# Two attention layers and two feed-forward layers on one core: float16 parts for the second stage's projections, and first loads issued one phase earlier

### Which function is being tuned?

```python
x = x + attn_a(layernorm(x))   # 16 heads of 16, causal, W_qkv and W_out
x = x + ffn(layernorm(x))      # x @ int4-simulated kernel + bias + (x @ a) @ b
x = x + attn_b(layernorm(x))   # 16 query heads, 4 key/value heads, rotated pairs, Wq, Wk, Wv, Wo
x = x + ffn(layernorm(x))      # the same weights again

# attn_b
q, k, v = x @ Wq, x @ Wk, x @ Wv
k, v = repeat each key/value head 4 times
q, k = _rope(q, cos, sin), _rope(k, cos, sin)     # r0 = x0*cos - x1*sin, r1 = x0*sin + x1*cos
p = softmax(q k^T / sqrt(256));  out = (p v) @ Wo
```

### What was edited?

The query, key and value weights of layer b are scaled in the weights phase and split into two float16 parts; the value columns are scaled by their norms, and the rows of the out weights by the inverse. In the second token stage the turned tile is split into two float16 parts too (ScalarE the high, VectorE the low one), and each projection is the sum of three float16 terms. The low parts of the rotated queries move from VectorE to GpSimd; that of the keys stays. The first loads of each later phase are issued at the end of the phase ahead, into buffers and semaphores that both share. The last broadcast of the reciprocals in each attention phase is issued as four loads.

```diff
 # weights phase: loads into q_b, kv_b; then
+                sp.dma_start(after["x"][:, :, :], x_in[0:BANK, :].rearrange("(p s) e -> p s e", s=SUB))\
+                    .then_inc(after["loaded"], 16)
...
+                pool.wait_ge(high, EC + 3)
+                nc.gpsimd.tensor_tensor(w["q_b"][1][:, :, :], q_b[:, :, :], w["q_b"][0][:, :, :], ALU.subtract)
+                nc.gpsimd.tensor_tensor(w["kv_b"][1][:, :, :], kv_b[:, :, :], w["kv_b"][0][:, :, :], ALU.subtract)
...
-                nc.vector.tensor_tensor(square_b[:, :, E:E + KB], w["kv_b"][:, :, 0:KB], w["kv_b"][:, :, 0:KB],
-                                        ALU.mult).then_inc(squared, 1)
+                dve.wait_ge(loaded, 16 * (3 + SUB))
+                for c in range(EC):
+                    four = kv_b[:, c, KB:].rearrange("p (g o d) -> p g o d", o=1, d=D).broadcast_to([P, NG, G, D])
+                    nc.vector.tensor_tensor(square_vb[:, c, :].rearrange("p (g j d) -> p g j d", g=NG, j=G), four, four,
+                                            ALU.mult)
+                nc.vector.tensor_tensor(square_b[:, :, E:], kv_b[:, :, :], kv_b[:, :, :], ALU.mult).then_inc(squared, 1)
...
 # first token stage, end of the load queue
+                for c in range(NC):
+                    sp.wait_ge(parts_stored[c], 16 * PARTS * (TILES - 1))
+                apart(sp, const["spare"])
+                load_operands(sp, after["q_ops"], after["k_ops"], q_scr, k_scr, 0, 0, False, after["loaded"])
...
 # second token stage: the same at its end, and
-            flip_q = two("flip_q", [P, EC, BANK])
+            flip_q = [[sb(f"flip_q{k}_{p}", [P, EC, BANK], F16) for p in range(PARTS)] for k in range(2)]
...
-                        for e in range(EC):
-                            mm = nc.tensor.matmul(proj[c % 2][:, :], W_OF[kind][:, e, at_c * P:(at_c + 1) * P],
-                                                  flip_q[k % 2][:, e, :], start=(e == 0), stop=(e == EC - 1))
+                        for wp, xp in TERMS:
+                            if c == 0 and xp == 1:
+                                pe.wait_ge(flip_q_low, t + 1)
+                            for e in range(EC):
+                                mm = nc.tensor.matmul(proj[c % 2][:, :], W_OF[kind][wp][:, e, at_c * P:(at_c + 1) * P],
+                                                      flip_q[k % 2][xp][:, e, :], start=((wp, xp, e) == (0, 0, 0)),
+                                                      stop=((wp, xp) == TERMS[-1] and e == EC - 1))
...
+                def low(c, t):
+                    pool.wait_ge(high_ready, NC * t + c + 1)
+                    nc.gpsimd.tensor_tensor(part[c][1][:, :], turned[c][:, :], part[c][0][:, :], ALU.subtract)\
+                        .then_inc(low_ready, 1)
...
                         nc.gpsimd.tensor_tensor(turned[c][0:rows, :], turned[c][0:rows, :], swapped[c][0:rows, :],
                                                 ALU.add).then_inc(turned_ready, 1)
+                        if c:
+                            low(c - 1, t)
...
                     if attend:
                         first_residual(*attend)
-                    if project and rotate:
-                        low(0, *rotate)
-                    if attend:
                         scale_and_offset("a", *attend)
-                    if project and rotate:
-                        low(1, *rotate)
+                    if project and to_q:
+                        low_flipped(*to_q)
                     if multiply:
                         second_residual(*multiply)
                     if project and rotate:
-                        low(2, *rotate)
+                        low(*rotate)
...
 # attention phases, end of the load queue
                 store(BATCH * NG - 2)
                 spread_recip(BATCH * NG - 1)
+                for k in range(2):
+                    sp.wait_ge(out_stored[k], 16 * (BATCH * NG // 2 - 1))
+                apart(sp, const["spare"])
+                load_rows(sp, after["att"], after["x"], out_scr, after["x_in"], 0, 0, after["loaded"])
                 store(BATCH * NG - 1)
...
+def load_rows(sp, att, x_tile, attended, x_in, r, k, loaded):
+
+    b, half, row = rows_of(4 * r + k, r, k)
+    for c in range(EC):
+        src = attended[bass.ds((b * NG + 2 * c) * P, 2 * P), half * BANK:(half + 1) * BANK]
+        sp.dma_start(att[:, c, :], src.rearrange("(h r) t -> h r t", r=2 * D)[:, 0:D, :]).then_inc(loaded, 16)
+    sp.dma_start(x_tile[:, :, :], x_in[bass.ds(row, BANK), :].rearrange("(s p) e -> p s e", p=P)).then_inc(loaded, 16)
```

More of the change, by code:

```diff
@@ L52 @@
 TINY = 1e-18
+TERMS = [(0, 0), (1, 0), (0, 1)]
 HIDDEN = -1.0e30
@@ L195, in _ @@
                                               start=(c == 0), stop=(c == EC - 1))
+                for f in range(EC):
+                    for c in range(EC):
+                        mm = nc.tensor.matmul(turned_v[:, EC + f:EC + f + 1], square_vb[:, c, f * P:(f + 1) * P],
+                                              ones[:, 0:1], start=(c == 0), stop=(c == EC - 1))
                 mm.then_inc(summed, 1)
@@ L294, in _ @@
                     twice = by_q_b[:, :, :, :].rearrange("p g j m -> p (g j m)").unsqueeze(2).broadcast_to([P, E // 2, 2])
-                    wide = w["q_b"][:, c, :].rearrange("p (m two) -> p m two", two=2)
+                    wide = q_b[:, c, :].rearrange("p (m two) -> p m two", two=2)
                     then(nc.vector.tensor_tensor(wide, wide, twice, ALU.mult))
                     twice = by_k_b[:, :].unsqueeze(2).broadcast_to([P, KB // 2, 2])
-                    wide = w["kv_b"][:, c, 0:KB].rearrange("p (m two) -> p m two", two=2)
+                    wide = kv_b[:, c, 0:KB].rearrange("p (m two) -> p m two", two=2)
                     then(nc.vector.tensor_tensor(wide, wide, twice, ALU.mult))
+                dve.wait_ge(rooted, 4)
+                then(nc.vector.tensor_scalar(norm_vb[:, :], norm_vb[:, :], TINY, None, ALU.max))
+                then(nc.vector.reciprocal(by_vb[:, :], norm_vb[:, :]))
+                then(nc.vector.tensor_scalar(by_vb[:, :], by_vb[:, :], UNIT, None, ALU.mult))
+                for c in range(EC):
+                    ins = nc.vector.tensor_tensor(kv_b[:, c, KB:], kv_b[:, c, KB:], by_vb[:, :], ALU.mult)
+                ins.then_inc(scaled, 1)
+                then(nc.vector.tensor_scalar(rows_vb[:, :], rows_vb[:, :], TINY, 1.0 / UNIT, ALU.max, ALU.mult))
+                for c in range(EC):
+                    nc.vector.tensor_scalar(w["out_b"][:, c, :], w["out_b"][:, c, :], rows_vb[:, c:c + 1], None, ALU.mult)
                 dve.wait_ge(allmax, 1)
@@ L331, in rows_of, with project_phase @@
     return b, half, b * T + half * BANK
-def project_phase(nc, tag, w, const, x_in, q_scr, k_scr, v_scr):
+def project_phase(nc, tag, w, const, x_in, q_scr, k_scr, v_scr, first, after):
     NORM, FLIP, PROJECT = range(3)
@@ L349, in project_phase @@
         sem = lambda name: ctx.enter_context(nc.semaphore(tag + name))
-        x_tile = [sb(f"x_tile{k}", [P, SUB, E]) for k in range(4)]
+        x_tile = [first["x"]] + [sb(f"x_tile{k}", [P, SUB, E]) for k in range(1, 4)]
         normed = [sb(f"normed{k}", [P, SUB, E]) for k in range(2)]
@@ L358, in project_phase @@
         proj = [ps(f"proj{k}", [P, BANK]) for k in range(USES)]
-        x_loaded = [sem(f"x_loaded{k}") for k in range(2)]
+        x_loaded = [first["loaded"], sem("x_loaded1")]
         stats_done, moments_done, std_ready = sem("stats_done"), sem("moments_done"), sem("std_ready")
@@ L543, in _, with residual_phase @@
                 rounds(body, 3)
-def residual_phase(nc, tag, w, const, x_in, x_out, attended, out_w, project=None):
+def residual_phase(nc, tag, w, const, x_in, x_out, attended, out_w, first, project=None, after=None):
     ATTEND, FFN = range(2)
@@ L566, in residual_phase @@
         sem = lambda name: ctx.enter_context(nc.semaphore(tag + name))
-        four = lambda name, shape: [sb(f"{name}{k}", shape) for k in range(4)]
+        four = lambda name, shape: [sb(f"{name}{k}", shape) if k or name not in ("x_tile", "att") else None for k in range(4)]
         two = lambda name, shape: [sb(f"{name}{k}", shape) for k in range(2)]
         sems = lambda name: [sem(f"{name}{k}") for k in range(2)]
-        x_tile = four("x_tile", [P, SUB, E])
-        att = four("att", [P, EC, BANK])
+        x_tile = [first["x"]] + four("x_tile", [P, SUB, E])[1:]
+        att = [first["att"]] + four("att", [P, EC, BANK])[1:]
         x1, x2 = four("x1_", [P, SUB, E]), two("x2_", [P, SUB, E])
@@ L585, in residual_phase @@
         y_ffn = ps("y_ffn", [P, SUB, E])
-        loaded, x2_stored = [sem(f"loaded{k}") for k in range(4)], sems("x2_stored")
+        loaded, x2_stored = [first["loaded"]] + [sem(f"loaded{k}") for k in range(1, 4)], sems("x2_stored")
         y_att_ready = sem("y_att_ready")
@@ L617, in load @@
                 def load(t, r, k):
-                    b, half, row = rows_of(t, r, k)
```

(110 more changed lines are left out.)

75 lines of the change are left out of this document (43 added, 32 removed).

### What did one profiled run look like?

One profiled execution on the slowest core, in us unless ns is written; L12 is line 12 of the kernel. 1 busy time (PEld: TensorE's weight loads), 2 busy tenths in 40 slices (PEclk: granted clock), 3 DMA queues, 4 the chain that ended last, 5 costly groups with the idle time before them and its releaser, 6 DMA issues. The chain is left out here.

```text
span 5226.6 us, 126092 instructions
## 1 busy us (share of the span) xinstructions
PE 4805.7 (92%) x46168; PEld 1758.8 (34%) x46168; DVE 4696.2 (90%) x9136; ACT 4198.9 (80%) x8044; POOL 1374.7 (26%) x2943
## 2 busy tenths in 40 slices
PE   7979888988889887999699999999999999999799
PEld 4632222222222225776122222222222222222188
DVE  7879999999999975998899999999999999999355
ACT  3538888888888884666499999999999999999743
POOL 0004554554555453556000100001010101010122
PEclk8979999999999998999699999999999999999999
DMA  5753444344444425554111111111111111111166
GB/s 173 243 153 72 87 91 91 84 89 93 87 85 91 91 66 162 160 163 128 33 42 51 48 49 49 49 50 47 51 47 51 46 54 43 55 42 50 54 194 177
DMA packets 380763, 455.99 MB, mean 87 GB/s; under 512 B 129840, under 2 KB 274768, under 8 KB 380144
## 3 DMA queue, kind: packets, MB, share of 16 engines
q1 hardware_dynamic: 380144, 447.93, 32.7%
HBM read 265.19 MB, written 178.26 MB: 85 GB/s over the span
## 5 line engine op out<-in xcount | busy, mean ns | idle before, releaser
L1424 DVE TENSOR_REDUCE b_bank_max<-b_scores 128x2 f32<-128x1024 f32 x2048 | 2337.7, 1214 | 27.7 <-PE b_scores L1257 27.2
L1363 ACT ACTIVATE b_probs<-b_scores_t 128x512 f32<-128x512 f32 x4096 | 2226.7, 597 | 162.7 <-PE b_scores_t L1270 78.0
L1363 ACT ACTIVATE a_probs<-a_scores_t 128x512 f32<-128x512 f32 (+1 forms) x2560 | 1284.1, 555 | 292.6 <-PE a_scores_t L1270 266.4
L1288 PE MATMUL b_out_acc<-b_probs,b_v_ones 128*32 128x256 f32 x16384 | 1308.6, 391 | 45.8 <-issue 24.1
L1418 DVE CUSTOM_DVE_ANT_0 a_added<-a_scores,hide 128x128 bf16<-128x128 f32 (+3 forms) x2048 | 909.1, 486 | 93.1 <-PE a_scores L1257 74.2
L1257 PE MATMUL b_scores<-b_k_ops,b_q_ops 48*128 48x512 f16 x4096 | 792.8, 383 | 44.1 <-DVE b_bank_max L1424 26.1
L1270 PE MATMUL b_scores_t<-b_q_ops,b_k_ops 50*128 50x512 f16 x4096 | 800.7, 387 | 16.7 <-ACT b_probs L1363 14.0
L1288 PE MATMUL a_out_acc<-a_probs,a_v_ones 128*32 128x256 f32 (+1 forms) x10240 | 763.6, 370 | 2.4 <-ACT a_out_tile L1346 2.4
L1194 POOL TENSOR_SCALAR_AFFINE_SELECT a_probs<-a_probs 128x128 f32<-128x128 f32 x2048 | 556.3, 292 | 431.0 <-ACT a_probs L1363 421.4
L1257 PE MATMUL a_scores<-a_k_ops,a_q_ops 48*128 48x512 f16 (+3 forms) x3072 | 520.9, 336 | 128.8 <-DVE a_bank_max L1424 54.7
L1288 PEld LDWEIGHTS b_out_acc<-b_probs,b_v_ones 128*32 128x32 f32 x16384 | 324.5, 108 | 911.1 <-issue 496.3
(11 more groups left out here) (161 smaller groups left out, 4073.3 us busy)
## 6 DMA issues: line engine op xcount, KB each, us to landing
t_x_tile<-in_x SPq DMA_DIRECT2D x64, 512.0 KB, 4.0
a_recip_wide<-recip_a SPq DMA_DIRECT2D x64, 512.0 KB
attended_a<-a_out_tile SPq DMA_DIRECT2D x64, 512.0 KB, 9.5
b_recip_wide<-recip_b SPq DMA_DIRECT2D x64, 512.0 KB
attended_b<-b_out_tile SPq DMA_DIRECT2D x64, 512.0 KB, 2.7
a_q_ops<-q_parts_a SPq DMA_DIRECT2D x384, 64.0 KB, 5.1
a_k_ops<-k_parts_a SPq DMA_DIRECT2D x384, 64.0 KB, 5.3
b_q_ops<-q_parts_b SPq DMA_DIRECT2D x384, 64.0 KB, 2.3
```

The lines of the kernel that those rows point to most:

```text
L1288: mm = nc.tensor.matmul(out_acc[32 * j:32 * j + 32, to:to + queries], v_ones[g][:, i, j % KH, :], probs[(g * NB + n) % NB_BUF][:, j, at:at ...
L1363: nc.scalar.activation(probs[(g * NB + n) % NB_BUF][:, j, 0:WIDTH[n]], scores_t[(G * NB * g + x) % ST][:, 0:WIDTH[n]], ACT.Exp, scale=unsc ...
L1424: ins = nc.vector.tensor_reduce(dst, bank[:, :, 0:hi - lo], AX.X, ALU.max)
```

### How fast was the old version?

| | |
|---|---|
| time, median of 3 runs | 5230.84 us (5228.17 to 5231.22) |
| profiled execution | 5228.32 us, span 5226.6 us |
| TensorE busy | 4805.7 us (92%) |
| VectorE busy | 4696.2 us (90%) |
| ScalarE busy | 4198.9 us (80%) |
| GpSimd busy | 1374.7 us (26%) |
| mean granted TensorE clock | 0.978 |

### What was predicted before the run?

TensorE was taken as the second token stage's limit, with VectorE and GpSimd close behind. Projections 35, early loads 16 and the other hand-overs with weight setup 4 summed to 55 us gained: 5176 us, range 5145 to 5203.

### Faster or slower?

New time over old: 0.9953, so close to no change.

| | before | with the change |
|---|---|---|
| time, median of 6 runs | 5231.03 us (5228.17 to 5233.57) | 5206.02 us (5203.49 to 5208.52) |
| ratio, 95% interval | | 0.9953 (0.9940 to 0.9966) |
| profiled execution, span | 5226.6 us | 5201.8 us |
| mean granted TensorE clock | 0.978 | 0.978 |
| GpSimd busy | 1374.7 us | 1439.8 us |

The account below looks back on a forecast made before the run.

Parts of the forecast that it names:

- the 35 forecast: Second token stage, 32 tiles: TensorE relieved of 45 us, counted as 35 us because VectorE and GpSimd are close behind.
- Hand-overs: Before the second and last token stages: first loads issued by the phase ahead take off 8 us each, 16 us.
- The weight setup and the other three hand-overs: Longer weight setup, waiting for all loads before its second squares, and three other phase changes: guessed gain 4 us together.
- TensorE relieved of 1.4 us a tile: Second token stage's projections: 5.48 us a tile in float32 become 4.0 us in three float16 terms, 45 us over 32 tiles.
- VectorE near 13 us a tile: Second token stage: VectorE loses two 944 ns low parts, gains a 1.2 us subtract, staying just under TensorE's new 13.3 us.
- GpSimd as the limit: Second token stage: GpSimd's operations and waits in sequence, 15.9 us a tile against 14.6, giving 5251 us; slower got 0.03.
- the 1.5 us assumed: Second token stage: each of the two operations added to GpSimd takes near 1.5 us, making about 12 us a tile.

### Why was the prediction right in direction and wrong in size?

The main cause of the outcome: the 25 us come from the hand-overs (each phase's first loads issued by the phase ahead, and the last broadcast in four loads), and the float16 projections brought the kernel nothing on balance. With the hand-overs alone, float32 projections kept, the kernel took 5203.1 us (5201.8 to 5207.2), as short as the whole change with 5206.0 us (5203.5 to 5208.5). The float16 parts did shorten TensorE's projections, but VectorE, working through its instructions in order, then set the tile at 14.41 us, where it had been 14.78: the second token stage gained 9.1 us, and not the 35 forecast. Against the kernel with the hand-overs alone, the longer weight setup (7.0 us) and a longer hand-over into layer b's attention (2.7 us) gave that back.

Point by point:

- **Hand-overs, forecast 16 us before the second and third token stage, 20 us over all.** Right in mechanism, and near in size. TensorE's idle time between phases fell by 10.2 us before the second token stage (26.8 to 16.7 us) and by 11.2 us before the third (28.1 to 16.9 us). Of these, 3.2 and 3.4 us are not the early load, and the forecast did not price them: the last broadcast of the reciprocals of layer a, in four loads, was used 4.4 us after its issue (1967.53 to 1971.92) where the single one took 7.6 us (1966.39 to 1973.97), and that of layer b 4.4 where it took 7.8. That leaves 7.0 and 7.8 us for the early loads, 15 of the 16 forecast. The hand-overs into the attention phases gained next to nothing (0.6 us with the stage ahead, and 0.6 us lost).
- **The weight setup and the other three hand-overs, a guessed gain of 4 us together.** Wrong in sign. The first token stage began 2.65 us later, although its tile was already loaded; with the hand-overs alone it began 7.0 us earlier than in the change (41.54 against 48.58 us). Those 7.0 us are the price of the longer setup. In the trace 4.7 of them are there by the sum of the squares' pairs, ahead of which VectorE stood 7.45 us for all loads before its second squares, a wait that the forecast named and did not price.
- **TensorE relieved of 1.4 us a tile.** Nearly right: the projections took 5.48 us a tile and now 4.4 us.
- **VectorE near 13 us a tile, just under TensorE's 13.3, so 35 of 45 us are kept.** This is the step that failed: VectorE's time for a tile was taken as its busy time less what was moved away, and it came to 14.41 us. The second token stage became 9.1 us shorter, not 35. VectorE fills the tile: 46.9 of 50 us busy, and the rest waits inside its own order. Per tile, two low parts of 0.93 us went and one of 1.21 us came, as forecast. Not forecast were two costs. The reciprocal now waits 0.62 us for ScalarE's square root (10.5 us over 17 tiles), because the low part that stood between the two, and hid that wait, had moved to GpSimd. And the small operation behind it (`t_offset_a`, 4 numbers a row of the first normalisation) grew from 0.62 to 1.09 us in the mean, since it falls into GpSimd's longer run of instructions. Before, VectorE waited 0.85 us a tile for TensorE. The sum is 14.78 - 0.85 - 1.86 + 1.21 + 0.62 + 0.47 = 14.37 us, beside 14.41 measured.
- **That VectorE is the limit is shown, not only argued.** With a third of the projections' matmuls left out, and with them TensorE's wait for the low input part, the kernel took 5207.5 us, no less. With VectorE's subtract for that part left out as well it took 5183.6 us. With all the work kept and the subtract only moved ahead of the reciprocal, where it fills the wait, the kernel took 5188.1 us; the second token stage was then 468.5 us, 27 us under the kernel before, so most of the 35 us was to be had by order alone. With GpSimd's two low parts left out of the change it took 5182.5 us, and the offset operation 0.33 us.
- **GpSimd as the limit, the way to a slower kernel, 15.9 us a tile.** It did not come: GpSimd idled 3.3 us a tile (56.4 us over 17 tiles), waiting for VectorE's first shuffle of the tile. Its two operations took 1.16 us each, less than the 1.5 us assumed. The harm that they do is to VectorE, 21 to 24 us over 32 tiles, by holding up one operation.

The blocking itself: in the trace the offset operation takes 0.16 us when no GpSimd instruction runs and 1.12 us when one began just ahead, and then it ends within 0.02 us of that one. The Trainium skill, on the page "SBUF — State Buffer", section "Who interferes with whom", states that a VectorE instruction with two SBUF inputs contends with a GpSimd instruction that reads SBUF, that the port pair which they share is an exclusive lock, and that issue order decides who blocks. The trace agrees: the offset operation reads two small SBUF tiles, in 29 of the 32 tiles of the stage it began behind a GpSimd instruction, and its length was what was left of that one. VectorE's low input part, with one of its inputs in PSUM, is not held up: where it and a GpSimd addition started together (at 2250.06 us, in the kernel without GpSimd's low parts), it took 1.22 us and the addition 1.26 us, as long as each takes elsewhere.

What stays open: how much further the stage falls when the reordering and a shorter GpSimd run come together, and whether the setup's 7.0 us can be hidden, by a wait for fewer loads to begin with; neither was tried. Layer b's attention was 2.8 us longer in the changed kernel's trace with no change inside its loop; runs of one kernel differ by 5 us and more, so no cause is given for it.

### What carries over to other kernels?

When an engine that is busy for the whole stage is relieved, price the next engine by its order, with the waits that a removed instruction had been hiding, and not by busy time less what was taken away: here 13 us by subtraction became 14.4. Before moving work from VectorE to GpSimd, look for small VectorE operations with two SBUF inputs that will fall into GpSimd's run: here one such operation cost 21 to 24 us. And try the order: the place of one instruction was worth 18 us here. Time the parts of a combined change one by one: here one part alone gave all of the gain.

### What did the runs show that was not expected?

An operation on 128 x 4 numbers cost as much as a subtract of 128 x 1024: 1.09 us a tile against 1.21. The mean hides two cases: in the stretch 2100:2350 the median in the change was 1124 ns, without GpSimd's low parts 163 ns, with single values up to 1190 ns. One load of 512 KB, issued as four, was used 3.2 us sooner after its issue. The DMA view of the kernel before, 1960 to 1980 us in 40 slices of 0.5 us (busy share of the 16 DMA engines in tenths, and GB/s):

```profile
DMA  0000019999940002122222222100000000599000
GB/s 0 0 0 0 0 28 398 410 393 426 393 115 0 0 0 49 57 106 98 115 98 98 106 98 115 74 33 0 0 0 0 0 0 0 246 401 401 0 0 0
```

The store of 2 x 512 KB issued at 1962.11 keeps the engines at nine tenths and about 400 GB/s. The single load issued at 1966.39 keeps them at two tenths and about 100 GB/s. The Trainium skill, on the page "DMA: Bandwidth & Descriptors", section "Rules for kernel authors", states that an outermost dimension of fewer than 16 confines a transfer to at most that many engines; the single load has 4 outermost, each of the four 32. The low share agrees with that; no run here counts the engines.
